# Local attention stack: when GpSimd rotates, and where VectorE adds the rotated parts

### Which function is being tuned?

```python
def l2norm(t):
    return t / jnp.maximum(jnp.linalg.norm(t, axis=-1, keepdims=True), 1e-12)

def rotate_half(x):
    x1, x2 = jnp.split(x, 2, -1)
    return jnp.concatenate([-x2, x1], -1)

def attn_layer(x, Wqkv, qs, ksc, Wo):        # 16 heads of 64, windows of 32 rows
    q, k, v = (sh(t) for t in jnp.split(x @ Wqkv, 3, -1))
    q = l2norm(q) * qs
    k = l2norm(k) * ksc
    q = q * cos * scale + rotate_half(q) * sin * scale
    k = k * cos * inv + rotate_half(k) * sin * inv
    out = local_attention(q, k, v)
    return out.transpose(0, 2, 1, 3).reshape(b, n, INNER) @ Wo

for i in range(DEPTH):                       # DEPTH = 6
    x = attn_layer(shift_tokens(x), Wqkv[i], q_scale[i], k_scale[i], Wo[i]) + x
    x = ffn_layer(shift_tokens(x), ln_g[i], ln_b[i], W1[i], b1[i], W2[i], b2[i]) + x
```

### Which lines change?

POOL's rotations of q (and of k) wait for DVE's cosine products of the same rows, where they waited for ACT's copies `raw` of them. In DVE's list the sum of squares of q stands ahead of the cosine products of k; both additions follow the maxima and stand ahead of the roots, where one stood between the cosine products of k and the other at the end, after the residual. Nothing of the computation changes.

```diff
             def rotate(a, op):
-                need(pool, raw_ready, a, 2 * op + 2)
+                need(pool, u_ready, a, 2 * op + 2)
                 need(pool, added[op], a, 0)
...
                 if b2_:
                     normalize(b2_)
                 if a:
+                    squares(a, 0)
                     cosine(a, 2)
-                    squares(a, 0)
-                    add_turned(a, 0)
                     cosine(a, 3)
                     squares(a, 1)
...
                 if g and now.stage == 2:
                     hidden(now, 2)
                 if a:
+                    add_turned(a, 0)
+                    add_turned(a, 1)
                     roots(a)
                 if g and now.stage == 3:
                     settle_tile(g)
                 if b2_:
                     residual(b2_)
-                if a:
-                    add_turned(a, 1)
                 if g and now.stage == 0:
                     moments(g)
```

### What does the profiler show before the change?

One profiled execution on the slowest core, in us unless ns is written; L12 is line 12 of the kernel. 1 busy time (PEld: TensorE's weight loads), 2 busy tenths in 40 slices (PEclk: granted clock), 3 DMA queues, 4 the chain that ended last, 5 costly groups with the idle time before them and its releaser, 6 DMA issues. The chain is left out here.

```text
span 6656.3 us, 212423 instructions
## 1 busy us (share of the span) xinstructions
PE 5814.7 (87%) x78176; PEld 3437.3 (52%) x78176; DVE 5445.3 (82%) x9914; ACT 4031.7 (61%) x8862; POOL 2855.6 (43%) x3081
## 2 busy tenths in 40 slices
PE   6996888888889888888888888868999949998888
PEld 2443556555556555555565556633444423434555
DVE  7886999999999999999999999977666568874444
ACT  3664677777777777777777777745444435662221
POOL 1323666666666666666666666620211212230000
PEclk8998999999999999999999999989999978999999
DMA  3110222222222222222222222214222121110000
GB/s 76 42 37 22 73 57 58 71 60 58 59 69 62 60 62 69 57 57 71 63 56 59 69 60 60 59 55 150 72 74 67 50 55 42 40 33 29 0 0 13
DMA packets 326522, 370.40 MB, mean 56 GB/s; under 512 B 80208, under 2 KB 219600, under 8 KB 325584
## 3 DMA queue, kind: packets, MB, share of 16 engines
q1 hardware_dynamic: 325584, 357.87, 20.9%
HBM read 115.64 MB, written 39.85 MB: 23 GB/s over the span
## 5 line engine op out<-in xcount | busy, mean ns | idle before, releaser
L1611 POOL TENSOR_TENSOR rot_local<-raw_local,tab_local 128x512 f32<-128x512 f32 x768 | 1254.2, 1658 | 133.2 <-ACT raw_local L1813 119.4
L1652 PE MATMUL pA_local<-wqkv_local,xsT_local 128*128 128x512 f32 x2304 | 1196.0, 615 | 79.7 <-issue 60.6
L1619 POOL TENSOR_TENSOR qk_local<-qk_local,inv_local 128x1024 f32<-128x1024 f32 x384 | 733.2, 1909 | 1089.0 <-DVE inv_local L1975 905.2
L1936 DVE TENSOR_TENSOR qk_local<-raw_local,tab_local 128x512 f32<-128x512 f32 x768 | 1059.9, 1399 | 3.2 <-ACT raw_local L1813 3.2
L1853 ACT ACTIVATE pr_local<-pS_local,mx_local 128x64 f32<-128x64 f32 x3072 | 648.1, 366 | 69.4 <-DVE mx_local L1987 68.5
L1813 ACT ACTIVATE raw_local<-pA_local 128x512 f32<-128x512 f32 x768 | 459.1, 640 | 378.1 <-PE pA_local L1652 357.4
L1981 DVE TENSOR_TENSOR qk_local<-qk_local,rot_local 128x1024 f32<-128x1024 f32 x384 | 654.8, 1705 | 6.0
L857 DVE TENSOR_REDUCE peaks_low_rank<-ring_low_rank 128x1 f32<-128x512 f32 (+3 forms) x608 | 398.2, 663 | 268.2 <-PE ring_low_rank L743 156.1
L943 ACT ACTIVATE prob_low_rank<-s_low_rank 128x1024 f32<-128x1024 f32 (+3 forms) x384 | 310.1, 811 | 418.8 <-PE s_low_rank L793 387.7
L1652 PEld LDWEIGHTS pA_local<-wqkv_local,xsT_local 128*128 128x128 f32 x2304 | 372.6, 192 | 256.8 <-issue 213.2
L1686 PEld LDWEIGHTS pT_local<-ident,qk_local 128*128 128x128 f32 x3072 | 363.1, 143 | 261.4 <-issue 164.8
(11 more groups left out here) (404 smaller groups left out, 12106.3 us busy)
## 6 DMA issues: line engine op xcount, KB each, us to landing
v_local<-vt_local SPq DMA_DIRECT2D x3072, 64.0 KB
scratch_low<-split_low_rank SPq DMA_DIRECT2D x64, 384.0 KB, 2.6
k_low_rank<-scratch_low SPq DMA_DIRECT2D x128, 128.0 KB
q_low_rank<-scratch_low SPq DMA_DIRECT2D x32, 384.0 KB
k_mha<-scratch_mha SPq DMA_DIRECT2D x96, 96.0 KB
wqkv_local<-in_local_wqkv SPq DMA_DIRECT2D x36, 256.0 KB, 4.1
k_rope<-scratch_mha SPq DMA_DIRECT2D x96, 96.0 KB
q_low_rank<-scratch_low SPq DMA_DIRECT2D x32, 256.0 KB
```

The lines of the kernel that those rows point to most:

```text
L1611: ins_ = pool.tensor_tensor(ro[:, :, m * half:(m + 1) * half], rw[:, :, (1 - m) * half:(2 - m) * half], sine, ALU.mult)
L1619: pool.tensor_tensor(part, part, inv[:, m, :].unsqueeze(2).broadcast_to([P, H, DH]), ALU.mult).then_inc(scaled[m].sem, 1)
L1652: pe.matmul(bank_of(now, "p", j)[:], xsT[a.s % 4][:, 0:P], wqkv[:, j * CW:(j + 1) * CW], start=True, stop=True) \
L1936: dve.tensor_tensor(qk[a.s % 2][:, j, :].rearrange("p (h d) -> p h d", d=DH), raw[:, j, :].rearrange("p (h d) -> p h d", d=DH), table, ALU ...
```

### What were the times without the change?

| what | before |
|---|---|
| median of 3 runs | 6653.15 us (6652.44 to 6653.36) |
| the profiled execution | 6658.01 us |
| its span | 6656.3 us |
| PE busy | 5814.7 us (87%) |
| DVE busy | 5445.3 us (82%) |
| ACT busy | 4031.7 us (61%) |
| POOL busy | 2855.6 us (43%) |
| POOL rotations, 768 of 128x512 | 1254.2 us, 1658 ns each |
| POOL scalings, 384 of 128x1024 | 733.2 us, 1909 ns each |
| DVE cosine products, 768 of 128x512 | 1059.9 us, 1399 ns each |
| DVE additions, 384 of 128x1024 | 654.8 us, 1705 ns each |

### Did it help?

The kernel now needs 1.3% less time.

The kernel after takes 6565.6 us (median of 4 runs, 6563.18 to 6567.82) where the kernel before takes 6652.8 us: 87 us less, ratio 0.9871, 95% interval 0.9853 to 0.9888. The profiled execution has a span of 6564.3 us. The time is faster, as forecast, but by 87 us instead of 217 us, and it lies inside the range of 6330 to 6600 us.

The account below looks back on a forecast made before the run. The prediction took DVE as the limit before, then PE and the loop through maxima, additions, roots, scalings, transposes and scores. A step of 18.1 us saves 1.13 us; over 192 steps 217 us: 6653 - 217 = 6436 us, range 6330 to 6600.

Parts of the forecast that it names:

- Turn-taking of DVE and POOL: In the local stack, two-input SBUF products of DVE and POOL run in turn, inflating DVE's step by 3.9 us.
- The new collision: Both scalings run back to back after the roots; the next tile's first cosine product waits, 0.8 us a step on average.
- PE as the next limit, at 94% of a step: With DVE's need at 15.4 us, PE's 17.0 us of work at an estimated 94% makes a step 18.1 us.
- The additions in the loop: Both additions, 2.4 us, stand ahead of the roots; if the loop outgrows DVE's freed time, 6710 us; slower 0.11.

### Why was the prediction right in its cause and wrong in its size?

The main cause of the 87 us is that DVE stands still behind POOL far less, and what limits the gain is PE: its own work and pauses, and its waits for ACT's exponentials and for the scaled rows. POOL's rotations used to run at the same time as DVE's cosine products; with the rotations' wait put in alone, the products fell from 1399 to 828 ns and the kernel took 6534.5 us, 116 us less. The new list of DVE, which puts both additions between the maxima and the roots, took 29 us of that back. With the list put in alone the kernel took 6622.9 us, 27 us less than before: the additions fell to 1212 ns, and the products, at 1462 ns, kept their stretch.

**Turn-taking of DVE and POOL: right.** The prediction read from the trace that DVE's products and additions, which have two inputs in SBUF, run in turn with POOL's products, and that DVE's need would fall from 18.5 to 15.4 us a step. The kernel after has DVE busy for 495.57 of 600 us in steps of 18.75 us, 15.5 us. Sums, maxima and normalize, which read at most one input from SBUF, were not stretched beside a rotation: at 2633.93 the two instructions of normalize took 1.29 us beside one, and the sum of squares behind them 1.21 us. The Trainium skill's page "SBUF — State Buffer", section "Who interferes with whom", states it as a rule: a DVE instruction with two SBUF inputs contends with a GpSimd instruction that reads SBUF, and the port pair is an exclusive lock. The traces agree: a cosine product is 0.68 us alone and was 1.40 us on average in the kernel before, where the rotations ran at the same time; there, an addition that began inside a scaling of 1.90 us ended 1.1 us after it, and alone an addition takes 1.21 us.

**The new collision: right.** The prediction gave 0.8 us a step for first cosine products behind the two scalings, which now run in one piece. In one step two products that began inside the scalings took 2.94 us together, in the next, which began as the scalings ended, 1.29 us. The mean product is 842 ns as against 680 ns alone; four of them make 0.65 us a step, with whatever else stretches them.

**PE as the next limit, at 94% of a step: this is the step that failed, a term that was mis-sized.** The prediction took a step to be PE's 17.0 us of work at 94%, 18.1 us, the 94% being an estimate with no row behind it; a step of the kernel after is 18.75 us. The 94% left PE 1.1 us of idle time a step; the kernel after has 1.82 us, and 541.51 of 600 us busy is 90%. Of the 1.82 us, 1.06 us are pauses ahead of PE's instructions for which the profile shows no other engine, and the trace of before already had 1.05 us of them, 164.3 us in 156 steps. The estimate thus left nearly nothing for waits on other engines. PE's 16.9 us of work and these pauses make 18.0 us; the forecast 18.1 us was about that floor, without the 0.49 us that PE waits for the exponentials and the 0.27 us for the scaled q. Those two are 0.76 us a step. The kernel before had 1.17 us of waits that another engine ended, so to end every one of them would have given about 1.17 x 192 = 225 us, and the forecast took 217 us of it. The change in these waits, 0.41 us a step, is 79 us of the 87.

**The additions in the loop: named, but not priced.** The prediction said that 2.4 us of additions would stand between the maxima and the roots, and put nothing for them into its sum. They delay the scaling of q, and PE comes for the scaled q before it is there: 100 waits and 42.5 us in 160 steps, where the kernel with the changed wait alone, whose roots follow the maxima at once, has 24 waits and 20.0 us in 161. With the new list and the old wait it was 60.7 us in 99 waits over 158 steps, where the kernel before has 27.8 us in 20. With 1.35 us of needless sums added at that place the kernel took 6676.7 us, about 114 us more than the kernel after, and PE's wait for the scaled q grew to 123.1 us. Moving the addition for q alone ahead of the maxima gave nothing that could be measured, 6560.9 us: it took away the wait for the scaled q (1.2 us left), and gave PE another, 27.3 us in 160 steps, since the same addition then delayed the step of the feed-forward part that empties PE's banks. It also ran beside POOL's rotations of k there, and the mean addition rose from 1244 to 1515 ns.

**ACT's exponentials, which the prediction left out.** PE waited for them 111.2 us before and 78.9 us after. In the kernel after, two wide instructions for the exponentials of a step in place of sixteen took that wait away and gained only 20 us, since PE then waited for the scaled q instead (42.5 to 98.9 us). In the kernel with the changed wait alone, the same edit gained 55 us. So in the kernel after two waits stand one behind the other, and each hides part of the other; in the kernel with the wait alone one of them is short.

Open: what PE's pauses without a releaser are. They were 1.05 to 1.15 us a step in every kernel, at the same four lines, and none of the kernels was made to vary them.

### What carries over to other kernels?

When an engine is busy 96% of the time, compare the mean of its instructions with the shortest of the same shape: where the mean is double, as here (1.40 against 0.68 us), look for an engine whose work runs at the same time; one semaphore that shifted that work beside instructions of another kind gave most of the stretch back. Then do the sum for the next engine before forecasting: its work, plus the pauses in its trace that nothing is seen to release, was a floor here that no kernel went under, and only its waits on other engines were there to be gained. And don't move work off a crowded moment into the stretch that this next engine waits for: here the wait alone gained 116 us, and the new list, which also removed stalls of DVE, took 29 us of it back.

### What did the runs show of the hardware?

- POOL stands still too: a rotation took 1658 ns on average in the kernel before, beside DVE's products, and 1275 ns in the kernel after, where few of them run beside it, and the copy of the tail of k (128x256) fell from 1569 to 729 ns.
- Small instructions can be caught as well: with the wait alone, the second instruction of the roots (128x32) took 0.65 us while POOL copied the tail of k beside it, though it is a TENSOR_SCALAR with one input, and ended with the copy. In the step before, with POOL idle, it took 0.18 us. Over 161 steps its mean was 370 ns, so it was caught often. The rows, from the timeline of that kernel:

```profile
2622.85 0.73 POOL L1630 TENSOR_TENSOR kT_local<-kT_local,one 128x256 f32<-128x256 f32 x1
...
2622.96 0.65 DVE L1963 TENSOR_SCALAR seed_local<-size_local 128x32 int32<-128x32 int32 x1
```

- Two instructions of 128x512 of ACT do the exponentials of a step in 2 x 685 ns where sixteen of 128x64 take 3.4 us.
